# A two-layer adaLN transformer kernel: VectorE's side jobs at other chunks, and the last down product taken in pieces

### What is the reference?

```python
    h = _layernorm(x, axis=-1) * (1 + cb) + sb
    x = x + gb * _L1_ffn_ref(h, L1_ffn_w_gate_up, L1_ffn_w_proj)
    ...
        gu = jnp.einsum('bsd,hd->bsh', x, wq_gu)
        gate, up = jnp.split(gu, 2, axis=-1)
        h = jax.nn.silu(gate) * up
        hn = rms_norm(h)
        wq_p = ternary_quant(w_proj)
        return jnp.einsum('bsh,dh->bsd', hn, wq_p)
```

### What does the change do?

In layer 1, `normalise` of tile 2 moves from chunk 6 to chunk 1 of tile 0; `statistics` of tile 3 from chunk 4 of tile 0 to chunk 2 of tile 1, and `normalise` of tile 3 from chunk 6 to chunk 4 of tile 1. `hidden_low` stays at chunk 3 in tile 0, moves from chunk 3 to chunk 6 in tile 1, and from chunk 3 to chunk 2 in tile 2. (EARLY is 2, OWN_UNIT 3 and DOWN_AT 2.) The last tile's down product goes chunk by chunk: chunks 0 to 4 of it after gate chunk 6, chunks 5 and 6 and then 7 after gate chunk 7, and the sum of squares behind them.

```diff
@@ -825,8 +825,22 @@
                                                    start=(c == 0 and part == 0),
                                                    stop=(c == C1 - 1 and part == HL - 1))
                     mm.then_inc(s["d_mm"], 1)
-                    if L and n == NTILE - 1 and j == 0:
-                        sum_squares(n)
+
+            def down_chunks(chunks):
+
+                s, n = S[1], NTILE - 1
+                for c in chunks:
+                    if c == 0:
+                        pe.wait_ge(s["d_t"], KT * n)
+                    pe.wait_ge(s["g_parts"], C1 * n + c + 1)
+                    for t in range(KT):
+                        for part in range(HL):
+                            mm = pe.matmul(ps[:, 6 + t // 2, D * (t % 2):D * (t % 2 + 1)],
+                                           gp[n % 2][part][:, c, P * t:P * (t + 1)], wp1r[:, c, :],
+                                           start=(c == 0 and part == 0 and t % 2 == 0),
+                                           stop=(c == C1 - 1 and part == HL - 1), skip_group_check=True)
+                        if c == C1 - 1 and t % 2 == 1:
+                            mm.then_inc(s["d_mm"], 1)
 
             for L in range(2):
                 s = S[L]
@@ -885,6 +899,8 @@
                             if L:
                                 sum_squares(n - 1)
                             down(L, n - 1)
+                        if L and n == NTILE - 1 and c == DOWN_AT + 4:
+                            down_chunks(range(DOWN_AT + 3))
                 if L == 0:
 
                     turn(S[1], "p", 0, lambda n, k: xn[:, n % 2, k, :])
@@ -892,7 +908,11 @@
                     pe.wait_ge(w1_in, 32)
                     pe.wait_ge(s["gmul"], C0 * NTILE)
                     project_qk(1, 0)
-                down(L, NTILE - 1)
+                    down(L, NTILE - 1)
+                else:
+                    down_chunks(range(DOWN_AT + 3, C1 - 1))
+                    down_chunks([C1 - 1])
+                    sum_squares(NTILE - 1)
 
 
         @block.scalar
@@ -1459,14 +1479,16 @@
                                 gated_low(m_ - 1)
                             if c == DOWN_AT and n >= 1:
                                 root_mean_square(n - 1)
-                            if c == 3 and n + 1 < NTILE:
+                            if n == 0 and c == 1:
+                                normalise(s, "f", EARLY)
+                            if n == 1 and c == DOWN_AT:
+                                statistics(OWN_UNIT)
+                            if n == 1 and c == DOWN_AT + 2:
+                                normalise(s, "f", OWN_UNIT)
+                            if c == (DOWN_AT if n == 2 else DOWN_AT + 1 if n == 0 else DOWN_AT + 4) and n + 1 < NTILE:
                                 hidden_low(n + 1)
-                            if m_ == 4:
-                                statistics(OWN_UNIT)
                             if c == DOWN_AT + 3 and n >= 1:
                                 scale_out(n - 1)
-                            if c == 6 and n + 2 < NTILE:
-                                normalise(s, "f", n + 2)
                     gated_low(C1 * NTILE - 1)
                     root_mean_square(NTILE - 1)
                     scale_out(NTILE - 1)
```

### What did one profiled run look like?

One profiled execution on the slowest core, in us unless ns is written; L12 is line 12 of the kernel. 1 busy time (PEld: TensorE's weight loads), 2 busy tenths in 40 slices (PEclk: granted clock), 3 DMA queues, 4 the chain that ended last, 5 costly groups with the idle time before them and its releaser, 6 DMA issues. The chain is left out here.

```text
span 961.6 us, 17815 instructions
## 1 busy us (share of the span) xinstructions
PE 883.2 (92%) x5086; PEld 459.9 (48%) x5086; DVE 747.5 (78%) x1820; ACT 479.4 (50%) x702; POOL 300.9 (31%) x456
## 2 busy tenths in 40 slices
PE   5998999999999999999999489999999999878995
PEld 3662433333433655655664223443344334656775
DVE  6749898998898266977778799889889874677664
ACT  2540766666666454231144306666666666465542
POOL 1340132112221112765535501222112223144355
PEclk9985999999999799999998659999999999999998
DMA  8397542355310303010012512110111000000001
GB/s 311 90 202 127 67 62 36 40 67 66 49 18 1 105 32 122 1 44 1 0 42 64 113 29 43 44 36 15 37 42 42 1 2 1 1 0 19 5 22 44
DMA packets 44665, 49.12 MB, mean 51 GB/s; under 512 B 8242, under 2 KB 38082, under 8 KB 44354
## 3 DMA queue, kind: packets, MB, share of 16 engines
q1 hardware_dynamic: 44608, 48.41, 23.8%
HBM read 35.66 MB, written 12.33 MB: 50 GB/s over the span
## 5 line engine op out<-in xcount | busy, mean ns | idle before, releaser
L991 ACT ACTIVATE shared<-ps 128x1024 f32<-128x1024 f32 (+3 forms) x384 | 297.6, 811 | 178.7 <-PE ps L683 176.6
L667 PE MATMUL ps<-ks_a,qs_a 96*128 96x512 bf16 (+3 forms) x768 | 234.4, 356 | 22.9 <-ACT vall_a L977 9.8
L1536 POOL TENSOR_SCALAR_AFFINE_SELECT shared<-shared 128x256 f32<-128x256 f32 x256 | 102.7, 408 | 436.0 <-ACT shared L991 432.7
L1206 DVE TENSOR_REDUCE mraw<-ps 128x1 f32<-128x512 f32 (+2 forms) x352 | 227.7, 681 | 14.5 <-PE ps L667 6.4
L683 PE MATMUL ps<-qs_a,ks_a 99*128 99x512 bf16 (+3 forms) x768 | 182.3, 331 | 0.7 <-ACT shared L991 0.4
L667 PEld LDWEIGHTS ps<-ks_a,qs_a 96*128 96x128 bf16 x768 | 69.2, 100 | 200.7 <-DVE mraw L1206 95.4
L701 PE MATMUL ps<-shared,vbuf 128*32 128x512 f32 (+3 forms) x1536 | 164.3, 501 | 0.7
L1203 DVE CUSTOM_DVE_ANT_0 ps<-ps,causal 128x384 f32<-128x384 f32 (+1 forms) x256 | 152.5, 652 | 7.2 <-PE ps L667 5.1
L683 PEld LDWEIGHTS ps<-qs_a,ks_a 99*128 99x128 bf16 x768 | 65.7, 99 | 65.1 <-ACT shared L991 36.5
L782 PE MATMUL ps<-hT,qs_a 128*128 128x512 f32 x192 | 85.2, 592 | 0.0
L786 PE MATMUL ps<-hp,gu1r 128*128 128x512 f32 x256 | 64.2, 404 | 12.4 <-DVE qs_a L1456 12.2
(11 more groups left out here) (166 smaller groups left out, 1095.3 us busy)
## 6 DMA issues: line engine op xcount, KB each, us to landing
qs_a<-q_parts SPq DMA_DIRECT2D x96, 128.0 KB, 3.8
ks_a<-k_parts SPq DMA_DIRECT2D x48, 128.0 KB, 5.6
q_parts<-shared SPq DMA_DIRECT2D x16, 192.0 KB, 2.8
q_parts<-attn_a SPq DMA_DIRECT2D x16, 192.0 KB, 2.8
xres<-in_x SPq DMA_DIRECT2D x4, 512.0 KB, 8.3
ks_a<-in_guT SPq DMA_DIRECT2D x1, 2048.0 KB, 7.4
out<-xres SPq DMA_DIRECT2D x4, 512.0 KB, 3.0
k_parts<-shared SPq DMA_DIRECT2D x4, 384.0 KB, 7.0
```

The source lines that it names most:

```text
L667: mm = pe.matmul(ps[:, bank, n * j:n * (j + 1)], qs[0:M_ROW, slot, half, h, P * q:P * (q + 1)], ks[0:M_ROW, slot, 0 if L else h, at:at + n ...
L991: act.activation(prob[:, k % RING, 2 * pair:2 * pair + 2, 0:TILE - off], ps[:, 4 + 2 * pair:6 + 2 * pair, 0:TILE - off], ACT.Exp).then_inc ...
L1206: dve.tensor_reduce(mraw[:, int(kind == "tail"), heads[0]:heads[-1] + 1, half * KT + q], ps[:, bank, 0:m * len(heads)].rearrange("p (h k) ...
L1536: pool.affine_select(out=v, in_=v, compare_op=ALU.is_ge, fill=0.0, base=0, pattern=[[0, 2], [1, P]], channel_multiplier=-1).then_inc(s["dg ...
```

### How fast was the old version?

| what | value |
|---|---|
| median of 3 runs | 963.13 us (961.71 to 964.68) |
| the profiled execution's own time | 963.3 us |
| its span | 961.6 us |
| TensorE busy | 883.2 us (92%) |
| VectorE busy | 747.5 us (78%) |
| 840 us to 860 us: TensorE busy, granted clock | 14.21 us, 0.91 |
| 940 us to 962 us: TensorE busy, granted clock | 11.20 us, 0.81 |
| gate products' waits for VectorE's `hh`, whole run | 11.1 us in 8 waits, the longest 3.6 us |
| `statistics(3)`, 850.13 us to 854.11 us | 4.0 us |
| `normalise` of tiles 2 and 3 | 1.37 us and 3.84 us |
| `hidden_low`, each | 2.3 us |
| 64 matmuls of a down product (line 824) | 7.92 us |
| 40 matmuls of gate products (line 786), five chunks, no wait between | 9.32 us |
| GpSimd's sum of squares of a chunk (line 1615), with no queue | 1.46 us |

### Did it help?

About level: a run takes 0.31% less time than it did.

The change makes the kernel faster by 0.3%: 960.88 us against 963.65 us (medians of 12 runs each), a ratio of 0.9969 with a 95% interval of 0.9958 to 0.998. The runs of the changed kernel lie far apart, from 957.37 to 962.62 us. The forecast was 955.0 us, with a range of 951.5 to 958.5 us.

What follows compares the result with a forecast made beforehand. TensorE was taken to bound layer 1's feed-forward, delayed by waits for banks that VectorE empties. Gains of 5.1 + 1.0 + 1.4 + 0.6 = 8.1 us gave 955.0 us, range 951.5 to 958.5 us.

Steps and rivals of the forecast that it cites:

- The gain in tile 0: First tile: TensorE's 3.58 us wait and the slow 16 products behind it both go, 3.6 + 1.5 = 5.1 us.
- Tile 1: Second tile: the 2.62 us wait for the normalising goes, but jobs still share chunks 4 to 6; 1 us of gain.
- the low clock removed from tile 0: First tile: 16 products after the wait take 5.48 us against 3.92 us later; 1.5 us of gain.
- the ways to end slower: Statistics and late low half each cost a wait with lowered clock, split delays last gate product: 967 us; chance slower 0.03.
- Tile 2: Third tile: low half moves beside the down product; a wait of about 1.3 us goes, with a little behind: 1.4 us.
- The split down product: Last tile: looks like 7 us of gain, but the root mean square starts near 952.0 against 952.23 us; 0.6 us taken.
- wait for the banks: Last tile: first down chunks may not overwrite banks before scaling ends at 939.88, some 2 us after TensorE gets there.
- the last gate product would come late: Last tile: after the bank wait, five chunks (about 5 us) and a gate product (1.9 us) end near 946.7 us.
- the chain behind it: After the last gate product: silu, product, square, GpSimd's sum, some 4 us; sum of squares, 1 us; root mean square near 952.0 us.

### Why was the prediction wrong?

The main cause: the jobs crowded into tile 1 left waits of 2.32 and 2.50 us on TensorE, and behind them its clock stood at 1.2 GHz for some 10 us. In the profiled executions tile 1 took 33.01 us against 30.13 us before the change, where 1 us less was forecast. With the low half for tile 2 made at chunk 3 again, and nothing else altered, tile 1 took 28.78 us and the kernel 956.98 us, a ratio of 0.9931 to the kernel before instead of 0.9969.

**The gain in tile 0 was right.** The forecast said that a wait of 3.58 us and the slow matmuls behind it would go, worth 5.1 us. Tile 0 went from 29.59 to 24.39 us, 5.20 us less. The statistics did fit into VectorE's idle stretch beside the down product. With these moves alone the kernel took 959.67 us, 0.36% below the kernel before.

**Tile 1 was the step that failed.** The forecast took 1 us of gain there. It saw that normalising, scaling and the low half would share chunks 4 to 6, and that the low half would stand directly ahead of its reader, but it did not add up the waits. They came to 4.8 us, against 5.2 us of waits before. Even that saving is not real. The second wait ends when VectorE has made the low half, 5.5 us after the end of the first, in every trace with this placement. At the low clock the matmuls between them take longer and hide a part of it; with the 2.1 us that they take at 2.4 GHz the second wait would be 3.4 us (an estimate). In two traces where the low clock ended before the second wait did, one of them of the kernel without the split, tile 1 took 30.33 and 30.34 us. So the placement by itself made tile 1 0.2 us longer than before the change, where 1 us less was forecast.

The normalising of tile 3 took 3.35 us in tile 1, hardly better than the 3.84 us at its old place. Here it ran beside GpSimd's sums of squares; in tile 0 of the kernel before, where one stood alone, it took 1.37 us. The Trainium skill, in "SBUF — State Buffer", section "SBUF: two separate sides", has VectorE and GpSimd share one pair of ports that one instruction holds whole. The traces agree in so far as the job is longer where GpSimd is busy. No run moved GpSimd's work away to prove it.

**The clock was priced for the wait that went, not for those that came.** The forecast booked 1.5 us for the low clock removed from tile 0. In its sum it gave none to the two new waits, although it named a wait with a lowered clock among the ways to end slower. In the profiled execution the matmuls behind them took 2.99, 3.75 and 1.91 us where 2.1, 2.1 and 1.04 us are the rule at 2.4 GHz. The first excess is hidden in the wait behind it; the rest, with what follows, made tile 1 2.7 us longer (33.01 us against 30.33 us). With idle matmuls put into the two waits the clock stayed up in the one trace taken, and tile 1 took 30.34 us although 3.96 us of work had been added. In all four traces with the waits left empty the clock fell behind the first one, for some 3 us or for some 10 us.

**The clock does not fall alike in each execution.** The changed kernel was traced twice. With waits of 2.32 and 2.50 us the clock was low for 10 us and tile 2's down product was slow: 962.18 us. With waits of 2.33 and 1.96 us it was low for some 3 us and the down product was not slow: 955.82 us. These two places make 4.2 of the 6.3 us between the two traces. The other 2.2 us arose ahead of the changed stages, where the program is the same. So, as far as two traces show, the clock of tiles 1 and 2 makes the greater part of the spread of the runs, from 955.4 to 962.62 us, and not all of it. VectorE's moves without the split fell into two groups, 955.0 to 956.1 us (9 runs) and 960.5 to 961.8 us (7 runs), with nothing between; the traces of one run from each group differ in the same places. The forecast of 955.0 us was that of the lowest group, and its range, up to 958.5 us, had no room for the other. The Trainium skill, in "TensorE: Matmul & The Clock Gate", section "What's actually happening", says that the window in which the clock gate's monitor looks at TensorE runs freely and does not start anew with the kernel. The traces fit this and do not prove it: much the same waits, in the same program, met a different clock. What decides which group an execution joins was not tried.

**Tile 2 came out at the forecast size, in part by luck.** The low half moved beside the down product: 1.4 us forecast, 1.45 us measured. But of the two waits of 1.30 and 1.28 us there 0.62 us was left, and a new one of 1.34 us came, for GpSimd's sum of squares, which the forecast did not have. Behind that new wait tile 2's down product took 9.41 us against 7.92 us in the profiled execution, 1.5 us that the forecast put at nothing. In six traces with this move it was slow in four (9.2 to 9.4 us); in the three without it, never. It was slow also with the low half for tile 2 made at chunk 3 again, where tile 1 ran at 2.4 GHz, so it does not follow from tile 1.

**The split down product was worth less than nothing.** The forecast took 0.6 us of gain; alone it made the kernel 0.15% slower (0.03% to 0.28%), 1.4 us. From the last tile's gate chunk 3 to the end the five traces with the split take 31.15 to 31.22 us and the four without it 30.57 to 31.00 us, so it costs 0.15 to 0.65 us there. The rest of the 1.4 us is not explained.

The forecast did see that TensorE would wait for the banks (1.82 us measured, "some 2 us" forecast). It also saw that the last gate product would come late: it ended near 945.3 us in a trace 1.35 us ahead of the old one, which is the forecast 946.7 us. The step that failed is the chain behind it. It counted silu, product, square and one of GpSimd's sums, 1.46 us. But ScalarE's high part and square of the chunk before stand in its queue behind the last silu, so the low parts and the sums of both chunks came after it. The timeline of the changed kernel (1057 is the silu, 1036 the high part, 1073 the square, 1476 the product, 1448 the low part, 1637 GpSimd's sum, 1455 the first step of the root mean square):

```profile
945.50 0.60 ACT L1057 ACTIVATE shared<-ps 128x512 f32<-128x512 f32 x1 [7.08 <-PE ps L786]
945.99 0.62 ACT L1036 ACTIVATE gp<-qs_a 128x512 fp32r<-128x512 f32 x1
946.23 0.69 DVE L1476 TENSOR_TENSOR qs_a<-ps,shared 128x512 f32<-128x512 f32 x1 [6.21 <-ACT shared L1057]
946.51 0.62 ACT L1073 ACTIVATE qs_a<-qs_a 128x512 f32<-128x512 f32 x1
946.84 0.68 DVE L1448 TENSOR_TENSOR gp<-qs_a,gp 128x512 fp32r<-128x512 f32 x1
...
947.21 3.15 POOL L1637 TENSOR_TENSOR ks_a<-ks_a,qs_a 128x512 f32<-128x512 f32 x2 [4.66 <-ACT qs_a L1073]
...
947.68 1.53 DVE L1448 TENSOR_TENSOR gp<-qs_a,gp 128x512 fp32r<-128x512 f32 x1 [0.17 <-ACT gp L1036]
...
951.57 0.16 DVE L1455 TENSOR_SCALAR rms<-ps 128x4 f32<-128x4 f32 x1 [2.35 <-PE ps L798]
```

The two low parts end only at about 947.5 and 949.2 us, each with 1.22 us of down product behind it, which is over at 950.49 us. GpSimd's two sums take 3.15 us and are over at 950.36 us, so without the low parts the sum of squares would start hardly earlier. It takes 1.02 us. The root mean square starts at 951.57 us, which is 952.92 us when the 1.35 us is added back, and not 952.0 us. Behind it the split saves half a microsecond (8.83 us to the end of the span against 9.37 us), as all four pieces of the product are ready.

So the sum, in the profiled executions: -5.20 in tile 0, +2.88 in tile 1, -1.45 in tile 2, +1.49 in its down product and +0.15 in the last tile make -2.1 us, against -8.1 us forecast. Of the 6.0 us between them tile 1 has 3.9 us, the down product 1.5 us and the last tile 0.75 us. In the trace of the changed kernel that took 955.82 us the same stages give -5.20, +0.20, -1.47, 0.00 and +0.22, or -6.25 us.

### What carries over to other kernels?

When side jobs are moved, add up the new waits of the engine that bounds the kernel as carefully as the old ones, stage by stage. Avoid a long job directly ahead of the product that reads it: here three chunk positions of one job were worth 4.2 us of tile 1 in one trace and 1.5 us in another, and some 3 to 4 us of the whole kernel by the ratios. Price the clock for the new waits as well (here 2.3 to 2.5 us each), and give the range room for both outcomes. If runs form two groups, look at them one by one before a median is compared, and look in two traces of one kernel how much of the difference lies outside the change. Splitting a last product helps only if its last piece, and not the queue of an engine that feeds it, ends the chain.

### What did the runs show of the hardware?

- Waits of about the same length may be followed by some 3 us, by some 10 us or by nothing of half the clock. A wait of 2.6 us before the turning of tile 3 left the matmuls behind it at full speed in one trace (3.91 us for 16) and not in another (4.67 us). Four traces with a wait of 2.3 us in tile 1 all had the clock at 1.2 GHz behind it, two for some 10 us and two for some 3 us.
- The low clock can last through useful work. In tile 1 it stood at 1.2 GHz while TensorE was busy for 1.65 of 2 us and for 2.00 of 2 us, in windows that followed the wait.
- A low clock that ends within the next wait costs nothing: with 3.53 us instead of 2.1 us for eight matmuls ahead of that wait, tile 1 took 30.33 us, as it did with the clock kept up by added matmuls (30.34 us).
- 3.96 us of useless matmuls in the waits made a tile 2.7 us shorter than in one trace without them (33.01 us), and left it as long as in another (30.34 us).
